# Softmax stretch of a two-layer graph kernel: second segment scans replaced by a maximum with a seed, a reach mask made beside the projection, degree factors moved behind the first edge loop

## The diff under test

The first 32 scans stay. The two sides are joined by a maximum right behind them, once per head, and the 32 second scans become 32 `scalar_tensor_tensor` operations that take `max(reach + seed, joined)`. `reach` is a new bf16 mask, 0 where an edge is in one segment with the tip of its visit and about -2^100 elsewhere; it is made by 8 scans (`side`, `g`) of `pen` behind tile 5 of the projection. The breaks `rst` are turned by TensorE ahead of the scores, and ScalarE, no longer VectorE, takes them from PSUM, as it does the column of weights in `valv`. The degree factors leave the front of the stretch: ScalarE copies the histogram out of PSUM, and VectorE and ScalarE finish the factors in the first steps of the layer norm, behind the first edge loop. The four products with `last` become one instruction, and the turned maxima land in banks 0 to 3 in place of 4 to 7.

```diff
 (TensorE)
             eng.wait_ge(s["spread_taken"], 1 + NT)
+            for side in range(2):
+                if side:
+                    eng.wait_ge(s["histo_taken"], 1)
+                for g in range(G):
+                    ins = pe.transpose(bank[(4, 6)[side]][0:H, g * P:(g + 1) * P], rst[:, side, g, :], ident[:, :])
+            ins.then_inc(s["rst_turned"], 1)
             for g in range(G):
...
             for side in range(2):
                 for g in range(G):
-                    pe.transpose(bank[(5, 7)[side]][0:H, g * P:(g + 1) * P], tip[:, side, g, :], ident[:, :])
-                    ins = pe.transpose(bank[(6, 4)[side]][0:H, g * P:(g + 1) * P], rst[:, side, g, :], ident[:, :])
+                    ins = pe.transpose(bank[(5, 7)[side]][0:H, g * P:(g + 1) * P], tip[:, side, g, :],
+                                       ident[:, :])
 (ScalarE)
-            eng.wait_ge(s["factors_in"], 1)
-            a.activation(hist_f[:, 0:2 * NT], hist_f[:, 0:2 * NT], ACT.Sqrt).then_inc(s["factors_out"], 1)
-
             eng.wait_ge(s["spread_taken"], 1 + NT)
             eng.wait_ge(s["histo_done"], 1)
+            a.copy(hist_f[:, :], bank[6][:, 0:4 * NT]).then_inc(s["histo_taken"], 1)
+            eng.wait_ge(s["rst_turned"], 1)
+            for side in range(2):
+                ins = a.copy(rst_h[0:H, side, :], bank[(4, 6)[side]][0:H, :])
+            ins.then_inc(s["rst_back"], 1)
+            a.copy(valv[:, :, 2 * H], wT[:, :])
             a.copy(sums[:, 0:live], zero1[:, :].broadcast_to([P, live])).then_inc(s["sums_zero0"], 1)
...
             for j in range(-2, NT + 1):
+                if j == 0:
+                    eng.wait_ge(s["factors_in"], 1)
+                    a.activation(hist_f[:, 0:2 * NT], hist_f[:, 0:2 * NT], ACT.Sqrt).then_inc(s["factors_out"], 1)
 (VectorE, behind tile 5 of the projection)
+                if n == 5:
+                    for side in range(2):
+                        turn = slice(None, None, -1 if side else 1)
+                        for g in range(G):
+                            v.tensor_tensor_scan(reach[:, side, g][:, turn], pen[:, side, g][:, turn], lowest, 0.0, ALU.add, ALU.max)
 (VectorE, softmax stretch)
-            then(v.tensor_scalar(hist_f[:, 0:NT], bank[6][:, 0:NT], 1.0, None, ALU.max))
...
-            eng.sem_inc(s["factors_in"], 1)
-            v.tensor_copy(valv[:, :, 2 * H], wT[:, :])
+            for h in range(H):
+                ins = v.tensor_tensor(seg[:, 0, h], seg[:, 0, h], seg[:, 1, h], ALU.max)
+                if h == 1:
+                    eng.wait_ge(s["rst_back"], 1)
+                    eng.wait_ge(s["carry_turned"], 1)
+                    v.tensor_tensor_scan(carry[0:H, 0, 1:VPAD + 1], rst_h[0:H, 0, :], bank[5][0:H, :], -BIG, ALU.add, ALU.max)
+                    v.tensor_tensor_scan(carry[0:H, 1, 0:VPAD][:, ::-1], rst_h[0:H, 1, ::-1],
+                                         bank[7][0:H, ::-1], -BIG, ALU.add, ALU.max).then_inc(s["carry_ready"], 1)
             v.memset(valv[:, :, NV - 1], 1.0)
-            eng.wait_ge(s["carry_turned"], 1)
-            for side in range(2):
-                ins = v.tensor_copy(rst_h[0:H, side, :], bank[(6, 4)[side]][0:H, :])
...
             for h in range(H):
                 for side in range(2):
                     for g in range(G):
-                        ins = scan(side, h, g, False)
-                then(ins)
-                v.tensor_tensor(seg[:, 0, h], seg[:, 0, h], seg[:, 1, h], ALU.max).then_inc(s["seg_ready"], 1)
+                        ins = v.scalar_tensor_tensor(seg[:, 0, h, g], reach[:, side, g], seed[:, side, g, h:h + 1], seg[:, 0, h, g],
+                                                     ALU.add, ALU.max)
+                    if side == 0:
+                        then(ins)
+                ins.then_inc(s["seg_ready"], 1)
...
-            for h in range(H):
-                ins = v.tensor_tensor(valv[:, :, H + h], mm[:, :, h], last[:, 0:SPREAD], ALU.mult)
-            then(ins)
+            then(v.tensor_tensor(valv[:, :, H:2 * H], mm, last[:, 0:SPREAD].unsqueeze(2).broadcast_to([P, SPREAD, H]), ALU.mult))
 (VectorE, behind the first loop)
-            eng.wait_ge(s["factors_out"], 1)
-            then(v.tensor_tensor(hist_f[:, 2 * NT:3 * NT], hist_f[:, 0:NT], hist_f[:, NT:2 * NT], ALU.mult))
-            then(v.reciprocal(fsrc[:, :], hist_f[:, 2 * NT:3 * NT]))
...
+                if j == -1:
+                    then(v.tensor_tensor(hist_f[:, NT:2 * NT], hist_f[:, NT:2 * NT], hist_f[:, 2 * NT:3 * NT], ALU.add))
...
+                    eng.sem_inc(s["factors_in"], 1)
+                if j == 0:
+                    eng.wait_ge(s["factors_out"], 1)
+                    then(v.tensor_tensor(hist_f[:, 2 * NT:3 * NT], hist_f[:, 0:NT], hist_f[:, NT:2 * NT], ALU.mult))
+                    v.reciprocal(fsrc[:, :], hist_f[:, 2 * NT:3 * NT])
```

More of the change, by code:

```diff
@@ L118, in gnn_kernel @@
         zero1 = sb("zero1", [P, 1])
+        lowest1 = sb("lowest1", [P, 1])
+        lowest = lowest1[:, :].broadcast_to([P, EB])
         hist_f = sb("hist_f", [P, 4 * NT])
@@ L277, in gnn_kernel @@
         logits_less = cut(hots, 0, SPREAD * H)
+        reach = cut(hots, 2 * BATCH * HOT - G * EB, G * EB).bitcast(BF16).rearrange("p (a g e) -> p a g e", a=2, g=G)
+        assert 2 * W4 <= 2 * BATCH * HOT - G * EB and SPREAD * H <= 2 * BATCH * HOT - G * EB
         lo_w = PICK * P // 2
@@ L298, in gnn_kernel @@
             edge_turned edge_taken last_taken row_index_ready ring_cleared near_cleared
-            hotT_ready hotT_used spread_done spread_taken histo_ready histo_used histo_done
+            hotT_ready rst_turned rst_back spread_done spread_taken histo_ready histo_used histo_done
             xp_done xp_taken xp_stored0 xp_stored1 W1_in
             scores_got0 scores_got1 scores_got2 scores_got3
-            as_turned first_scan carry_turned carry_ready seeds_turned seg_ready seg_turned exp_in exp_out logits_added logits_below logits_above logits_ready
+            as_turned first_scan carry_turned carry_ready seeds_turned seg_ready seg_turned exp_in exp_out logits_steps histo_taken
             factors_in factors_out scratch_used sums_zero0
@@ L306, in gnn_kernel @@
             bias0_in bias1_in columns_ready columns_spread self_in self_out dst_sq_in dst_sq_out self_ready dst_root_ready settled
-            xp_in0 xp_in1 x_in0 x_in1 self_scaled self_made self_taken mixed x_free
+            xp_in0 xp_in1 x_in0 x_in1 self_scaled self_made self_taken x_free
             moments_ready0 moments_mixed0 variance0 deviation0 normal_ready0
@@ L498, in _ @@
                 eng.wait_ge(s[f"scores_got{g}"], 16 * sum(u // P == g for u in fetched))
[L499 to L505, removed]
+            gp.tensor_tensor(logits, logits, adT[:, :, H:2 * H], ALU.add).then_inc(s["logits_steps"], 1)
+            eng.wait_ge(s["logits_steps"], 1)
+            gp.tensor_scalar(below, logits, 0.0, SLOPE, ALU.min, ALU.mult).then_inc(s["logits_steps"], 1)
+            eng.wait_ge(s["logits_steps"], 2)
+            gp.tensor_scalar(logits, logits, 0.0, None, ALU.max).then_inc(s["logits_steps"], 1)
+            eng.wait_ge(s["logits_steps"], 3)
+            gp.tensor_tensor(logits, logits, below, ALU.add).then_inc(s["logits_steps"], 1)
             eng.wait_ge(s["ring_cleared"], 1)
@@ L671, in _ @@
                 for g in range(G):
-                    ins = pe.transpose(bank[4 + h][:, g * P:(g + 1) * P], seg[:, 0, h, g, :], ident[:, :])
+                    ins = pe.transpose(bank[h][:, g * P:(g + 1) * P], seg[:, 0, h, g, :], ident[:, :])
                 ins.then_inc(s["seg_turned"], 1)
@@ L958, in _ @@
             v.memset(zero1[:, :], 0.0)
+            v.memset(lowest1[:, :], -BIG)
             eng.wait_ge(s["consts"], 2)
@@ L1097, in _ @@
             v.memset(carry, -BIG)
-            v.memset(rst_h[0:H], 0.0)
             def spread_step(i, b):
@@ L1141, in _, with scan @@
                             v.tensor_reduce(rst[:, side, :, h], pen[:, side], AX.X, ALU.min)
-            eng.wait_ge(s["spread_taken"], 1 + NT)
-            eng.wait_ge(s["histo_done"], 1)
-            then(v.tensor_scalar(hist_f[:, 0:NT], bank[6][:, 0:NT], 1.0, None, ALU.max))
[L1147 to L1152, removed]
-            eng.sem_inc(s["factors_in"], 1)
-            def scan(side, h, g, first):
+                if n == 5:
[3 more added lines that the diff above has]
+                            v.tensor_tensor_scan(reach[:, side, g][:, turn], pen[:, side, g][:, turn], lowest, 0.0, ALU.add, ALU.max)
+            eng.wait_ge(s["spread_taken"], 1 + NT)
+            def scan(side, h, g):
                 o, p_, d_ = seg[:, side, h, g, :], pen[:, side, g, :], bank[g][:, h * EB:(h + 1) * EB]
@@ L1157, in scan @@
                     o, p_, d_ = o[:, ::-1], p_[:, ::-1], d_[:, ::-1]
-                return v.tensor_tensor_scan(o, p_, d_, -BIG if first else seed[:, side, g, h:h + 1], ALU.add, ALU.max)
```

(28 more changed lines are left out.)

## The program it belongs to

```
xp = (x @ W).reshape(N, H, C)
a_src = einsum('nhc,hc->nh', xp, att_src); a_dst = einsum('nhc,hc->nh', xp, att_dst)
e = leaky_relu(a_src[src] + a_dst[dst], 0.2)          # self loops added to src, dst
m = segment_max(e, dst)
ee = exp(e - m[dst]); z = segment_sum(ee, dst)
out0 = relu(segment_sum(xp[src] * (ee / z[dst]), dst) + bias)
x1 = layernorm(x + out0)

w_out = segment_sum(w, src); w_in = segment_sum(w, dst)
c = w * rsqrt(w_out[src] * w_in[dst])
xs = x1 * rsqrt(max(deg_out, 1)); agg = segment_sum(xs[src] * c, dst) * rsqrt(max(deg_in, 1))
out = layernorm(x1 + relu(agg @ W1 + b1))
```

## The kernel as it stood

| what | before |
|---|---|
| median of 3 runs (lowest to highest) | 2231.74 us (2228.72 to 2233.22) |
| the profiled execution's own time | 2229.61 us |
| its span in the profile | 2227.8 us |
| VectorE busy over the span | 1368.0 us (61%) |
| TensorE busy over the span | 1774.4 us (80%) |
| GpSimd busy over the span | 1328.2 us (60%) |
| 541 to 606 us (softmax stretch and start of the loop): VectorE / TensorE / ScalarE / GpSimd busy | 55.59 / 23.24 / 27.24 / 33.53 of 65 us |
| 606 to 1185 us (first edge loop): TensorE / GpSimd busy, share of DMA | 470.09 / 426.31 of 579 us, 0.97 |
| 160 to 541 us (projection): TensorE / VectorE busy | 381.00 / 215.49 of 381 us |

### Profiler output for the unedited kernel

One profiled execution on the slowest core, in us unless ns is written; L12 is line 12 of the kernel. 1 busy time (PEld: TensorE's weight loads), 2 busy tenths in 40 slices (PEclk: granted clock), 3 DMA queues, 4 the chain that ended last, 5 costly groups with the idle time before them and its releaser, 6 DMA issues.

```text
span 2227.8 us, 34397 instructions
## 1 busy us (share of the span) xinstructions
PE 1774.4 (80%) x10072; PEld 986.5 (44%) x10072; DVE 1368.0 (61%) x3074; ACT 625.7 (28%) x1839; POOL 1328.2 (60%) x1251
## 2 busy tenths in 40 slices
PE   1979999997488887888886999998787877777721
PEld 0744545554366666666663447885111111211111
DVE  7175555566866666666665336662666666666686
ACT  0010000002375555555553443444000000000066
POOL 2057777775477777777771112444777777777700
PEclk9969999999699999999997999998999999999955
DMA  4623434343499999999995444553999999999987
GB/s 156 210 69 85 113 85 112 85 111 104 151 353 367 351 364 341 361 360 356 361 356 152 135 135 147 164 162 145 359 371 354 359 356 361 360 351 363 347 283 224
DMA packets 191505, 555.73 MB, mean 249 GB/s; under 512 B 46530, under 2 KB 49730, under 8 KB 191340
## 3 DMA queue, kind: packets, MB, share of 16 engines
q0 software_dynamic: 136576, 413.57, 51.6%
q1 hardware_dynamic: 46508, 121.84, 17.9%
q10 hardware_dynamic: 8256, 18.40, 2.3%
HBM read 550.55 MB, written 52.43 MB: 271 GB/s over the span
## 4 chain that ended last, share of the span: by engine, by line
PE 44%; DMA 27%; DVE 10%; issue 9%; POOL 8%; ACT 2%; POOLq 0%; SPq 0%; DVEq 0%; ACTq 0%
PE psum L621 15%; DMA rows<-y_rows,row_index 13%; DMA rows<-xp_rows,row_index 12%; POOL rows L488 8%; PE psum L737 6%; PE psum L688 5%; PE psum L695 4%; PE psum L748 3%; PE psum L761 3%; PE psum L753 3%; PE psum L581 2%; DVE vals L1315 1%; DVE sums L1158 1%; DVE sums L1008 1%; PE psum L640 1%
## 5 line engine op out<-in xcount | busy, mean ns | idle before, releaser
L1249 DVE TENSOR_TENSOR sums<-sums,psum 128x522 f32 (+1 forms) x880 | 609.8, 693 | 417.4 <-PE psum L695 208.2
L695 PE MATMUL psum<-rows,hots 128*64 128x512 f32 x1760 | 457.7, 611 | 128.7 <-DMA rows<-y_rows,row_index 116.3
L688 PE MATMUL psum<-rows,hots 128*64 128x256 f32 x3520 | 468.8, 392 | 112.9 <-DMA rows<-xp_rows,row_index 66.7
L488 POOL DMA_INDIRECT rows<-y_rows,row_index x440 | 438.9, 997 | 164.1 <-issue 85.9
L488 POOL DMA_INDIRECT rows<-xp_rows,row_index x440 | 439.1, 998 | 163.3 <-issue 89.6
L481 POOL DMA_INDIRECT sums<-source_scores,row_index x296 | 311.4, 1052 | 172.9 <-issue 89.9
L840 ACT ACTIVATE hots<-hots,vals 128x64 f32<-128x64 f32 x1320 | 329.1, 334 | 234.1 <-DVE hots L1217 234.1
L621 PE MATMUL psum<-Wt,rows 128*128 128x512 f32 x800 | 352.3, 599 | 0.0
L688 PEld LDWEIGHTS psum<-rows,hots 128*64 128x64 f32 x3520 | 262.3, 137 | 167.1 <-issue 73.5
L695 PEld LDWEIGHTS psum<-rows,hots 128*64 128x64 f32 x1760 | 110.2, 136 | 475.7 <-DVE sums L1249 258.4
L621 PEld LDWEIGHTS psum<-Wt,rows 128*128 128x128 f32 x800 | 151.4, 192 | 181.4 <-issue 181.4
(11 more groups left out here) (227 smaller groups left out, 1597.1 us busy)
## 6 DMA issues: line engine op xcount, KB each, us to landing
rows<-x_pairs SPq DMA_DIRECT2D x50, 512.0 KB, 5.7
rows<-xT SPq DMA_DIRECT2D x40, 512.0 KB, 4.2
xp_rows<-rows ACTq DMA_DIRECT2D x25, 512.0 KB, 4.9
rows<-xp_rows SPq DMA_DIRECT2D x50, 256.0 KB, 5.2
x_pairs<-rows SPq DMA_DIRECT2D x25, 512.0 KB, 3.6
y_rows<-sums SPq DMA_DIRECT2D x25, 512.0 KB, 2.6
out<-rows SPq DMA_DIRECT2D x48, 256.0 KB, 4.0
Wt<-W SPq DMA_DIRECT2D x2, 4096.0 KB, 15.1
```

The lines of the kernel that those rows point to most:

```text
L488: gp.indirect_dma_start(row_ring[u % RING], None, table, bass.IndirectOffsetOnAxis(ap=row_index[:, u:u + 1], axis=0), bounds_check=NP - 1, ...
L688: pe.matmul(psum[f * WIN:(f + 1) * WIN, 2 * b, c * C:(c + 1) * C], hot_slots[:, slot, h * WIN:(h + 1) * WIN], row_ring[k][:, h * C:(h + 1) ...
L695: ins = pe.matmul(psum[f * WIN:(f + 1) * WIN, 2 * b, :], hot_slots[:, slot, 0:WIN], row_ring[k][:, f * 512:(f + 1) * 512], start=True, sto ...
L1249: v.tensor_tensor(to, to, psum_flat[:, at:at + wide], ALU.add).then_inc(s[f"sums_taken{layer}"], 1)
```

## Forecast, written ahead of the run

VectorE's chain of waits was taken to bound the part before the first edge loop, gathers the loop behind. Savings 6 + 1.3 + 1.1 + 1.5 - 1 = 8.9 us gave 2222.8 us, range 2217.5 to 2227.5.

## Measured

New time over old: 0.9976, so close to no change.

| | before | after |
|---|---|---|
| median of 15 runs (lowest to highest) | 2229.97 us (2224.21 to 2236.06) | 2224.17 us (2220.53 to 2230.04) |
| ratio, with its 95% interval | | 0.9976 (0.9965 to 0.9987) |
| profiled execution: own time, span | 2229.61, 2227.8 us | 2228.5, 2226.7 us |
| stretch (see below) in the trace | 50.1 us | 46.8 us |

The kernel became 5.8 us faster by the medians; the interval stands for 2.9 to 7.8 us. The forecast was 8.9 us less, 2222.8 us, counted from 2231.74 us, the median of the first three runs; over 15 runs the kernel before has a median of 2229.97 us. The profiled execution after is one of the longer of its kernel, so its span is not compared with the other one; stages are.

What follows compares the result with a forecast made beforehand.

Steps and rivals of the forecast that it cites:

- The second pass saves 6 us: Before the first edge loop: 32 half-size operations take about 9 us in place of about 15 us for scans and joins.
- One product for four saves 1.5 us: Products with `last`: one product of 1800 elements takes about 2.0 us in place of 3.53, saving 1.5 us.
- What the stretch loses comes off the end: Between projection and first edge loop, waits run almost only through VectorE; time lost there should shorten the whole kernel.
- Copies to ScalarE, transposes ahead and joins in TensorE's waits save 1.3 + 1.1 - 1 = 1.4 us: Before the second pass: break copies save 1.29 us, moved transposes some 1.1; 1 us off for partly filled waits.
- The rival, gathers that hold the new operations: Second pass: GpSimd's gathers hold 32 operations up to 0.69 us each, 22 us, kernel 2236 us; chance of slower 0.04.
- The parts beside the path: Eight reach scans at 0.31 us fit VectorE's idle time beside the projection; late degree factors fit beside the first product.

## Looking back

### Why the prediction was right, and where its sum was off

The forecast was 2222.8 us, faster, with a range of 2217.5 to 2227.5; the kernel took 2224.17 us where it had taken 2229.97, a ratio of 0.9976 (0.9965 to 0.9987). The *stretch* below is the time from the last sum of the projection to the first one-hot block of the first edge loop; a *join* is the maximum of the forward and the backward scan of one head; the *tip copies* take the tips of the visits for TensorE to turn; the *logit steps* are GpSimd's four instructions on the edge logits.

The main cause of the gain is the cheaper second pass: in the traces 32 scans and four joins took 14.98 us, and the 32 operations that replace them take 9.08. The main cause why the stretch gained less than the forecast 8.9 us is a wait that the forecast did not have: two of the joins, moved ahead, stall for about 3.3 us each beside GpSimd's logit steps, so that the stretch of the traces became 3.3 us shorter, from 50.1 to 46.8 us.

That the time came within 1.4 us of the forecast is in part luck. The forecast was counted from 2231.74 us, the median of three runs, which is 1.8 us above the median of 15; and the medians moved by 5.8 us where the stretch of the traces accounts for 3.3.

- **The second pass saves 6 us: held, as far as the pass itself goes.** Half of a 256-element operation was to cost 0.27 us; 32 of them took 9.05 us, 0.28 each, and the pass went from 14.98 to 9.08 us, 5.9 less. But 2.8 of these 5.9 us are the four joins, which were not saved but moved ahead of the pass, into TensorE's waits, where the forecast had them almost free.
- **One product for four saves 1.5 us: held.** From its start to the one-hot block it went from 3.74 to 2.16 us.
- **What the stretch loses comes off the end: held as far as the runs reach.** With GpSimd's last three logit steps left out the stretch was 10.4 us shorter than before and the kernel 11.7 us faster (7.6 to 16.1). For the change itself the stretch is 3.3 us shorter in the traces and the medians differ by 5.8 (2.9 to 7.8); a second trace of it gave the same stretch to 0.1 us, while the edge loops of seven traces lasted 581.0 to 584.9 and 577.9 to 581.1 us without order. So 3.3 us lies within what was measured, and no run ties the rest to a cause.
- **Copies to ScalarE, transposes ahead and joins in TensorE's waits save 1.3 + 1.1 - 1 = 1.4 us: this step failed.** From the end of the projection to the second pass the kernel lost 4.2 us (21.5 to 25.7). The step held that a join costs 0.69 us wherever it stands, so that its place beside TensorE's transposes is nearly free. Without GpSimd's last three logit steps the same order reached the second pass after 18.7 us, 2.8 us sooner than before. Of these, 0.9 us are a wait of the tip copies that the kernel before had as well (1.31 us there, 0.45 without the steps); the other 1.9 us are what the order gains by itself, somewhat more than forecast, since the transposes behind the scans took 0.21 us each, and the score transposes that the forecast went by 0.14. With the three steps the order loses 7.0 us: 1.4 in the tip copies (1.82 against 0.45 us), 2.5 at the second join and 3.2 at the fourth, which take 3.9 us each where 0.65 is their own time. The kernel before had the joins behind GpSimd's logit steps, where at most gathers are issued.
- **That it is GpSimd and not the joins** was shown from both sides. In the kernel before, with GpSimd's last two logit steps held so that they met the joins, joins of 0.69 us became 1.12 and 1.75 us and the stretch 1.4 us longer. In the changed kernel with the joins put back behind the seeds, only the one join that met GpSimd's last logit step was slow (3.07 us), and the stretch was 45.8 us, shorter than with all joins ahead, although 2.8 us of joins stood on the path again. A first attempt at the collision, with the steps held until the carry scans, missed the joins by some tenths of a microsecond and left them at 0.69 and 0.76 us.
- **What sets the joins apart from the scans is, as far as the traces go, where the operands lie.** Eight scans that read one operand from PSUM took 3.07 us with and without GpSimd's instruction beside them; the joins read two operands from SBUF. The Trainium skill, "SBUF — State Buffer", section "Who interferes with whom", says the same: "A DVE instruction with two SBUF inputs contends with a GpSimd instruction that reads SBUF", and one with at most one SBUF input, outside its two-port modes, does not. The traces agree for both, 0.69 against 3.9 us for the joins and 3.07 us for the scans, but no run moved an operand of a join, and joins and scans differ in more than that. Two operands in SBUF are not the only form that waits: the tip copies read one, in SBUF, and took 1.82 us beside GpSimd's second logit step and 0.45 without it. Whether they ran in a two-port mode no run shows.
- **The rival, gathers that hold the new operations: did not happen.** The 32 operations ran beside the issue of the first gathers at 0.28 us each.
- **The parts beside the path: held.** The eight reach scans took 2.67 us behind tile 5, and VectorE still waited 2.08 us for a load behind them. Five operations of the late degree factors, from 1197.11 to 1198.00 us, filled a wait of 0.68 us beside the first product and 0.3 us more. Ahead of the scores, the eight transposes were paid back by the degree arithmetic but for 0.3 us.

### What to carry to other kernels

An operation that moves into a wait is free only if nobody else wants what it uses there. Before an operation of VectorE with two SBUF operands is put beside GpSimd arithmetic, look at GpSimd's rows of the same stretch: here a join (a maximum of two SBUF operands) of 0.65 us became one of 3.9, and the new order cost more than it hid. In these traces no semaphore is named for such a wait: the chain showed it as "issue", 2.51 and 3.60 us behind the joins' rows, and the timeline as one instruction six times as long as its neighbour.

### What the runs showed of the hardware that was not expected

- The wait goes almost to the end of GpSimd's instruction, not to a share of it: the join that waited for the last, two-operand logit step ended 0.54 to 0.56 us behind that step in three kernels (566.33 against 565.79, 565.11 against 564.57, 577.61 against 577.05), a little less than its own time of 0.65 to 0.69. In a fourth, where a join met only the last 0.21 us of that step, it took 0.76 us and also ended 0.55 us behind it (570.28 against 569.73). The tip copies ended 0.05 us behind the second logit step in all six traces that have it. Behind the third, one-operand step it ended 0.76 to 0.77 us ahead of the recorded end (559.73 against 560.50, 572.83 against 573.59), so there GpSimd let go some 1.3 us before its row ends (an estimate: 0.77 and the 0.54 us that the joins ended behind the other step). The Trainium skill, "SBUF — State Buffer", section "SBUF: two separate sides", has the ports that VectorE and GpSimd share held "for the whole instruction"; by the recorded spans, which are rough on GpSimd, the last step agrees with that and the third does not.
- GpSimd waited as well: its last logit step took 5.21 us in the changed kernel and 3.37 us with the joins behind the seeds. 560.58 + 5.21 - 3.37 = 562.42 us, about when the third join ended (562.55), although that join began 1.3 us after the step's row does. In the kernel before the same step took 3.37 us beside the same carry scans (560.44 to 563.81 us), with no join behind them, so those scans alone don't hold it. Why it waited for a join that began later stays open.
